# Cross attention: the second half of the next sequence's first stack is issued by GpSimd instead of SyncE

### Which function is being tuned?

```
def _L0_xattn_ref(target, source, target_mask, source_mask, Wq, bq, Wk, bk, Wv, bv):
    q = einsum('oc,bct->bot', Wq, target) + bq[None, :, None]
    k = einsum('oc,bcs->bos', Wk, source) + bk[None, :, None]
    v = einsum('oc,bcs->bos', Wv, source) + bv[None, :, None]
    # 16 heads of 16 channels each, t = s = 512, 16 sequences
    dot = einsum('bhdt,bhds->bhts', q, k) / sqrt(16)
    mask = target_mask[:, :, :, None] * source_mask[:, :, None, :]
    dot = mask * dot - (1.0 - mask) * 1e6
    amap = softmax(dot, axis=-1) * mask
    return einsum('bhts,bhds->bhdt', amap, v).reshape(b, 256, t)
```

### Which lines change?

The three transfers of half 1 of quad 0 are issued by GpSimd, behind the last low part of the split, for each next sequence and in the prologue. They count on a semaphore of their own, for which TensorE waits as well. The two waits ahead of them in GpSimd's program are those that SyncE has for the first half: that quad 0's stack has been read, and that the split is complete.

```diff
@@
-    STACKS = 16 * 8
+    STACKS = [16 * 5, 16 * 8, 16 * 8, 16 * 8]
+    HALF_STACKS = 16 * 3
@@
+        half_stacked = sem("half_stacked")
@@
+        def stack_half(b, q, i, eng):
+
+            base = 2 * DH * q if q < QUADS - 1 else 0
+            of = tile if q < QUADS - 1 else late
+            src = slice(base + DH * i, base + DH * (i + 1))
+            for n, (query, key) in enumerate(PAIRS):
+                r = SIDE * i + DH * n
+                eng.dma_start(stack[r:r + DH, q, :, :, :].bitcast(F32),
+                              of[src, query:key + 1:key - query].bitcast(F32)).then_inc(
+                                  half_stacked if (q, i) == (0, 1) else stacked[q], 16)
@@ SyncE, stack_quad (prologue)
                     for i in range(2):
-                        stack_half(b, q, i)
+                        if (q, i) != (0, 1):
+                            stack_half(b, q, i, sp)
@@ SyncE, body
                         wait_alone(sp, tile_low, 4 * (b + 2), (consts, 4))
-                        stack_half(b + 1, 0, 0)
+                        stack_half(b + 1, 0, 0, sp)
                     sums_out(g, 0)
                     if not last:
-                        stack_half(b + 1, 0, 1)
                         copy_late(b + 1)
@@ GpSimd, prologue
                 for name in TILES:
                     tile_low_part(0, name)
+                pool.wait_ge(tile_low, 4)
+                stack_half(0, 0, 1, nc.gpsimd)
@@ GpSimd, body
                     if not last:
                         tile_low_part(b + 1, TILES[3])
+                        wait_alone(pool, e_filled, UNITS * (g + 1), (consts, 5))
+                        wait_alone(pool, tile_low, 4 * (b + 2), (consts, 5))
+                        stack_half(b + 1, 0, 1, nc.gpsimd)
                     if not first:
                         residual(b - 1, g - 1, 3)
@@ ScalarE, tile_high_part
-                        act.wait_ge(stacked[0], STACKS * b)
-                        act.wait_ge(stacked[1], STACKS * b)
-                        act.wait_ge(stacked[2], STACKS * b)
+                        for q in range(QUADS - 1):
+                            act.wait_ge(stacked[q], STACKS[q] * b)
+                        act.wait_ge(half_stacked, HALF_STACKS * b)
                         act.wait_ge(late_copied, 16 * b)
@@ TensorE, max_scores
                     if k == 0 and p == 0:
-                        pe.wait_ge(stacked[quad], STACKS * (b + (q + 2) // QUADS + 1))
+                        pe.wait_ge(stacked[quad], STACKS[quad] * (b + (q + 2) // QUADS + 1))
+                        if quad == 0:
+                            pe.wait_ge(half_stacked, HALF_STACKS * (b + (q + 2) // QUADS + 1))
```

More of the change, by code:

```diff
@@ L941, in load_biases @@
                                     sp.dma_start(bias[n][r:r + DH, :], heads[q // 2, q % 2, i]).then_inc(w_loaded, 16)
[L943 to L951, removed]
                 def stack_aux(b, q):
@@ L962, in stack_quad @@
                     for i in range(2):
-                        stack_half(b, q, i)
+                        if (q, i) != (0, 1):
+                            stack_half(b, q, i, sp)
                 def copy_late(b):
                     if not (static(b) and b == 0):
-                        wait_alone(sp, stacked[QUADS - 1], STACKS * b, (consts, 4))
+                        wait_alone(sp, stacked[QUADS - 1], STACKS[QUADS - 1] * b, (consts, 4))
                     sp.dma_start(late[:].bitcast(F32), tile[P - 2 * DH:P].bitcast(F32)).then_inc(late_copied, 16)
@@ L1021, in body @@
                     wait_alone(sp, late_copied, 16 * (b + 1), (consts, 4))
-                    stack_half(b, 3, 0)
+                    stack_half(b, 3, 0, sp)
                     if not first:
@@ L1027, in body @@
                         sums_out(g - 1, 3)
-                    stack_half(b, 3, 1)
+                    stack_half(b, 3, 1, sp)
                     if not first:
@@ L1060, in body @@
                         stack_aux(b + 1, 1)
-                        stack_half(b + 1, 1, 0)
+                        stack_half(b + 1, 1, 0, sp)
                     reciprocals_out(g, 0)
@@ L1065, in body @@
                     if not last:
-                        stack_half(b + 1, 1, 1)
+                        stack_half(b + 1, 1, 1, sp)
                     reciprocals_in(g, 0)
@@ L1071, in body @@
                         stack_aux(b + 1, 2)
-                        stack_half(b + 1, 2, 0)
+                        stack_half(b + 1, 2, 0, sp)
                     reciprocals_out(g + 1, 1)
@@ L1077, in body @@
                     if not last:
-                        stack_half(b + 1, 2, 1)
+                        stack_half(b + 1, 2, 1, sp)
                     reciprocals_in(g + 1, 1)
```

### What does the profiler show before the change?

The page is one execution under the profiler, slowest core; times in us unless marked ns, Lnnn a source line. Parts: engine busy times, 40 slices in busy tenths (PEclk is TensorE's granted clock), DMA queues, the critical chain, the costliest instruction groups (busy, mean ns, idle before and its releaser), DMA issues. The chain is left out here.

```text
span 3091.0 us, 49889 instructions
## 1 busy us (share of the span) xinstructions
PE 2673.1 (86%) x15042; PEld 1817.1 (59%) x15043; DVE 1925.1 (62%) x3971; ACT 1352.9 (44%) x2725; POOL 1015.4 (33%) x1161
## 2 busy tenths in 40 slices
PE   7999999999999999992888888888889533299997
PEld 6888888888888888881333333333333111166665
DVE  6555555666555555553887778778777458544443
ACT  4333344444333334431566666667666512122221
POOL 1111121221111111213254465455545336522232
PEclk9999999999999999996899999999999866599999
DMA  3111001121111100105677777777677354455554
GB/s 110 41 41 41 17 24 41 41 82 69 42 41 41 41 20 21 41 28 105 100 128 118 126 130 128 120 133 125 123 126 116 68 209 160 167 92 102 99 99 81
DMA packets 140496, 265.50 MB, mean 86 GB/s; under 512 B 39168, under 2 KB 42112, under 8 KB 138896
## 3 DMA queue, kind: packets, MB, share of 16 engines
q1 hardware_dynamic: 114016, 201.88, 30.6%
q0 software_dynamic: 22192, 54.43, 8.7%
q10 hardware_dynamic: 4224, 8.39, 0.7%
HBM read 139.43 MB, written 64.90 MB: 66 GB/s over the span
## 5 line engine op out<-in xcount | busy, mean ns | idle before, releaser
L1389 DVE TENSOR_REDUCE b_negmax<-b_ps_s 128x2 f32<-128x1024 f32 x512 | 618.1, 1221 | 174.7 <-PE b_ps_s L1523 168.7
L1264 ACT ACTIVATE b_probs<-b_ps_s 128x1024 f32<-128x1024 f32 x512 | 516.9, 1021 | 246.4 <-PE b_ps_s L1534 244.5
L255 POOL TENSOR_SCALAR probs<-probs,rinv 128x256 f32<-128x256 f32 x256 | 242.5, 947 | 1100.5 <-DVE rinv L407 1100.5
L1523 PE MATMUL b_ps_s<-b_stack 54*128 54x512 f32 x1024 | 235.6, 457 | 109.9 <-DMA b_stack<-b_split 56.0
L289 ACT ACTIVATE probs<-ps_s,negmax 128x128 f32<-128x128 f32 x256 | 94.2, 368 | 481.7 <-DVE negmax L400 481.7
L1545 PE MATMUL b_ps_o<-b_probs,b_v_stack 128*32 128x512 f32 x2048 | 291.3, 643 | 5.7 <-ACT b_probs L1264 5.6
L1534 PEld LDWEIGHTS b_ps_s<-b_stack 56*128 56x128 f32 x1024 | 98.9, 190 | 326.2 <-issue 176.8
L1534 PE MATMUL b_ps_s<-b_stack 56*128 56x512 f32 x1024 | 257.6, 501 | 32.9 <-DVE b_negmax L1389 16.7
L511 PE MATMUL ps_proj<-xT_h,wq_h 128*128 128x512 f32 x512 | 215.8, 421 | 0.0
L1523 PEld LDWEIGHTS b_ps_s<-b_stack 54*128 54x128 f32 x1024 | 104.7, 201 | 168.0 <-ACT b_probs L1264 78.4
L2140 POOL DMA_INDIRECT out<-e_y,e_place_int x71 | 110.2, 1553 | 279.3 <-DMA out<-e_y,e_place_int 204.6
(11 more groups left out here) (277 smaller groups left out, 6703.9 us busy)
## 6 DMA issues: line engine op xcount, KB each, us to landing
b_stack<-b_split SPq DMA_DIRECT2D x288, 128.0 KB
e_row<-rows_by_expert SPq DMA_DIRECT2D x71, 258.0 KB
x_in<-in_x SPq DMA_DIRECT2D x16, 1024.0 KB, 7.5
x<-acc SPq DMA_DIRECT2D x16, 1024.0 KB, 5.0
b_out_tiles<-row_sum_inverses SPq DMA_DIRECT2D x64, 256.0 KB
b_stack<-b_late SPq DMA_DIRECT2D x96, 128.0 KB
acc<-in_x SPq DMA_DIRECT2D x8, 1024.0 KB, 6.1
acc<-x SPq DMA_DIRECT2D x8, 1024.0 KB, 5.9
```

Source lines behind the costliest of these rows:

```text
L255: nc.gpsimd.tensor_scalar(probs[:, s, P:3 * P], probs[:, s, P:3 * P], rinv[:, s, 1:2], None, ALU.mult).then_inc(probs_done, 1)
L1264: nc.scalar.activation(probs[:, k % 2, p, :, :], ps[:], ACT.Exp, scale=0.25).then_inc(e_done, 1)
L1389: nc.vector.tensor_reduce(negmax[:, k, p, :], ps[:], AX.X, ALU.max, negate=True).then_inc(m_reduced, 1)
L1523: ins = nc.tensor.matmul(ps[:, i, :], stack[rows, quad, 0, p, k * P:(k + 1) * P], stack[rows, quad, 1, p, :], start=True, stop=True)
```

### How fast was the old version?

| what | value |
|---|---|
| median time of three runs | 3093.89 us |
| profiled execution, its own time | 3092.47 us |
| its span | 3091.0 us |
| mean granted TensorE clock over the span | 0.934 |
| 1600 to 2380 us (cross attention): TensorE busy | 679.24 us of 780 |
| VectorE / ScalarE / GpSimd busy there | 611.23 / 520.17 / 406.71 us |
| granted clock, DMA share there | 0.93, 0.73 |
| 128 KB loads issued by GpSimd there (`b_out_tiles<-x`, 48 of them): GpSimd busy for one | 0.512 us |
| their time from issue to landing, min / median / max | 4.4 / 5.5 / 11.1 us |

### What was expected?

TensorE was taken to set the pace in cross attention (busy 679 of 780 us). 60 us over 15 sequences and 2 us in the prologue, less 10 us contention, gave about 52 us: 3042 us, 80% range 3022 to 3080.

### Faster or slower?

New time over old: 0.982, so faster.

The changed kernel takes 3043.22 us (median of four runs, 3030.81 to 3046.28) against 3094.32 us for the kernel before in the same comparison: a ratio of 0.982, 95% interval 0.9805 to 0.9836. The profiled execution spans 3044.8 us, against 3091.0 before.

The account below looks back on a forecast made before the run.

Parts of the forecast that it names:

- The wait: Cross attention, first row-maximum scores of each next sequence: of TensorE's 2.8 us wait for the first stack, 2.1 us saved.
- one term that did not come: At the same scores, some 0.7 us of the 2.8 us stays as a wait for exponentials that free their bank.
- the 5.5 us that its other loads took: GpSimd's 128 KB loads land in 5.5 us (median), so the half issued from about 1997 lands near 2004.
- The clock: The 5 us at half clock behind each wait did about 2.5 us of work; 1.9 us saved per sequence.
- the failed step: Contention of both halves, late copy and broadcast, with DMA engines full in the wait: 10 us taken off the gain.
- The total: 4.0 us in each of 15 sequences, 60 us, and 2 us in the prologue, less 10 us: about 52 us.
- The prologue: Before the loop, where TensorE's longest wait for the first stack (14.8 us) stands: 2 us saved.
- About 3.5 us earlier, and in parallel: Second half issued from GpSimd right after the split, about 3.5 us earlier and in parallel with the first half.
- The way to slower: GpSimd's loads land after 11.1 us in full DMA engines; each wait grows 2.2 us, about 3127 us; slower 0.06.

### Why the prediction came true, and which of its steps did not

The change moved one half (three transfers of 128 KB) of the next sequence's first stack from SyncE's queue to GpSimd's. The prediction was 3042 us; 3043.22 us was measured.

**The main cause.** In the kernel before, TensorE waited 2.8 us once per sequence for that half, because both halves, 768 KB, went through SyncE's queue: the six issues ended 5.8 us after the first began, and 9.8 us passed from the first issue to the scores. With one half in each queue, both issued at the start, the issues ended after 2.3 us and the scores started after 7.0 to 8.1 us, in 7 of 12 sequences without a wait for the data. Over 12 sequences the wait fell from 33.8 to 4.1 us and TensorE's busy time by 19.7 us, since the granted clock no longer fell behind the wait.

**The wait: right, with one term that did not come.** The prediction had 2.1 us of it saved per sequence and let 0.7 us stay as a wait for the exponentials; it was 29.7 / 12 = 2.5 us, and the scores' wait for the exponentials did not grow (37.6 us before, 37.4 after, in 12 sequences). GpSimd's transfers landed in 4.3 us (median, 5.6 at most in those sequences), not the 5.5 us that its other loads took.

**The clock: right, a little too large.** It expected 1.9 us per sequence back from the 5 us at a granted clock of 0.52; TensorE's busy time fell by 19.7 / 12 = 1.6 us. The matmuls whose pair took 0.79 us behind the wait took 0.50 us. This is the lower of the two levels, 1.2 GHz, entered after TensorE had stood idle. The Trainium skill, page "TensorE: Matmul & The Clock Gate", section "What's actually happening", describes such a gate, which halves the clock depending on how busy the engine has been; this trace agrees, with 0.64 in the wait, 0.52 behind it, and 1.00 in both places once the wait was gone.

**What took the rest: the failed step.** The prediction subtracted 10 us over the kernel, 0.7 us per sequence, for contention of both halves with the late copy and the broadcast. All waits for the stack that were left came to 4.1 us in 12 sequences. What came off instead is not in the sum: in the stall VectorE had caught up with its row maxima, and without it TensorE met it behind by up to 1.4 us. The waits for VectorE's maxima rose from 13.1 to 28.9 us, and those of the transposes for VectorE from 0.5 to 3.2 us: 1.5 us per sequence. Of this, 9.8 us are a new wait of 0.6 to 1.2 us soon behind the place of the stall, in 10 of 12 sequences. It follows the stall through the other kernels: it is absent before the change, with both halves in one queue and with the half issued late, where TensorE stalls for 2.1 us or more, and it stands in all 12 sequences, at 1.1 to 1.2 us, where the halves had half the bytes and the stall was gone. With VectorE's statistics moved behind turn (2, 1) it was gone too, and the wait for the maxima fell to 20.6 us, but the time of 3038.77 us can't be told from 3043.22 us.

**The total: partly luck.** A sequence gained 2.6 us, where the prediction had 4.0, or 3.3 with its deduction: 30.8 us in 12 sequences against 40. Outside them the profiled executions differ by 15.4 us against 12 in the sum, 0.8 of it from ahead of the stage. That makes 46.2 us, not 52. The medians lie 51.1 us apart because the profiled execution of the changed kernel, 3046.28 us, was the slowest of its four. So the hit within 2 us is owed in part to the spread of the runs and to the start and end of the stage.

**The prologue: not settled.** It was given 2 us. With only the prologue's half back on SyncE the first scores started 4.3 us later and the loop 1.1 us later, but the kernel took 3048.89 us, 5.7 us more than with the whole change (ratios 0.9842 to 0.9891 against 0.9805 to 0.9836). The 2 us lie between the two readings.

**"About 3.5 us earlier, and in parallel": in these runs neither sufficed alone.** The prediction didn't weigh the two. With both halves in SyncE's queue back to back, the second ahead of the row sums, the kernel took 3091.9 us, a ratio of 0.9987: an earlier place in the same queue is worth next to nothing. With the half in GpSimd's queue but issued 3.8 us later the kernel took 3143.1 us, slower than before. With both halves in GpSimd's queue, whose six issues end after 3.1 us, it took 3157.06 us. With both in SyncE's queue but half the bytes, which leaves half of the first stack out of the computation, it took 3054.73 us (one run), and its wait was gone (1.2 us in all from 1600 to 2300 us): the issues ended after 3.9 us instead of 5.2, and the transfers landed 2.3 us after their issue instead of 4.5 to 5.0. So it is the time to issue and land 768 KB that held TensorE, and both parts of it depend on the bytes.

The Trainium skill, page "DMA: Bandwidth & Descriptors", section "Issuing engines are not separate DMA queues", says that starting DMAs on several engines saves only the sequencer's issue time, which is usually small beside the DMA itself. The first half of this fits the change: against both halves on SyncE back to back, the issues ended 2.9 us sooner (2.3 against 5.2 us), and in the 5 sequences that still waited the scores started 7.4 to 8.1 us after the first issue instead of 9.1 to 9.3. From the end of issue to use it took 5.1 to 5.8 us instead of about 4, so the gain lies in the issue. The second half does not fit here, and the measurement decides: issue took 5.8 of the 9.8 us before. Nor does issue time explain the kernel with both halves on GpSimd, where 3.1 us of issue went with waits of 4.6 to 8.7 us.

**The way to slower** that the prediction named, GpSimd's transfers landing after about 11 us, didn't come with the change, but with both halves on GpSimd: they landed after up to 10.3 us.

**What stays open.** The 512 KB copy to `b_late` moved with the edits. It was issued about 6 us behind the first transfer in the kernel before and with both halves on SyncE, 3.4 to 5.2 us behind it, and behind the whole half of GpSimd, in the changed kernel, 0.3 us ahead of GpSimd's half where that was late, and, in 11 of 12 sequences, 1.1 us behind the first of six on GpSimd. With the half late and with six on GpSimd the scores started 11.5 to 13.0 us after the first issue. How much of their waits of about 5 us is due to that copy, and how much to GpSimd's queue, was not separated. For the same reason it is open what a second queue gives beyond the shorter issue. Nor was it tried whether another hardware queue in place of GpSimd's would do the same.

### What carries over to other kernels?

When an engine waits for a burst of transfers, measure from the first issue to the last landing before reordering: if moving an issue up in its queue is answered by slower issues and the same landing, a second queue that starts at the same moment can help. A stall of a few microseconds on TensorE can cost more than its length, because the clock falls behind it (here 1.6 us on top of 2.5), but count what other engines did in that stall: their backlog comes back as a new wait, here 1.5 of the 4.1 us that were freed per sequence. And look at what a transfer that leaves a queue held back there: in both kernels that became slower, a 512 KB copy went out earlier relative to the transfers that TensorE needed.

### What was not expected of the hardware?

- One queue against two: over 12 sequences each, 768 KB in six transfers took 9.1 to 9.3 us from first issue to use in SyncE's queue, 11.8 to 13.0 us in GpSimd's (with the 512 KB copy close by), and 7.0 to 8.1 us with three in each.
- SyncE's issue of such a transfer took 0.6 us, but 1.26 and 1.27 us for two of six in a row; six took 5.20 us with 128 KB each and 3.86 us with 64 KB each. A slow issue can be a sign of the bytes that its queue holds.
- Short waits can be followed by the low clock too. In one sequence of the changed kernel 0.89 us were left of the wait, 8.1 us after the first issue. The granted clock was 1.00 in the 7.6 us ahead of it, in which TensorE was busy for 5.55 us, and 0.50 in the 5 us behind it, and the pair of matmuls took 0.80 us where it takes 0.40 to 0.50 at full clock. Yet with both halves on SyncE the pair right behind a wait of 2.25 us took 0.51 us, and only the next ones about 0.80:

```profile
1681.47 1.61 POOL L920 DMA_DIRECT2D b_stack<-b_split  x3 [0.65 <-PE b_ps_s L1544]
...
1689.54 0.80 PE L1533 MATMUL b_ps_s<-b_stack 54*128 54x512 f32 x2 [0.89 <-DMA b_stack<-b_split]
```

```profile
1681.00:1688.60 7.60, 5.55 (x36) 1.84 (x34) 6.16 (x6) 4.89 (x5) 1.61 (x3) 1.00 0.73 146
1689.50:1694.50 5.00, 4.96 (x20) 1.62 (x22) 3.53 (x8) 1.92 (x4) 0.00 (x0) 0.50 0.64 146
```
